# Splitting expert weights on GpSimd: the next head's scaling is placed between high and low part, one unit later

**Trace summary.** The page is one execution under the profiler, slowest core; times in us unless marked ns, Lnnn a source line. Parts: engine busy times, 40 slices in busy tenths (PEclk is TensorE's granted clock), DMA queues, the critical chain, the costliest instruction groups (busy, mean ns, idle before and its releaser), DMA issues.

```text
span 2229.8 us, 37495 instructions
## 1 busy us (share of the span) xinstructions
PE 2068.3 (93%) x11382; PEld 1634.1 (73%) x11382; DVE 1524.3 (68%) x4369; ACT 1441.0 (65%) x3755; POOL 1301.8 (58%) x1458
## 2 busy tenths in 40 slices
PE   7899999999999999897988999999999999797895
PEld 6677777777777776676766787887878877676774
DVE  7768686868686858475667667667676675555557
ACT  5768686868686868443444778667787676533344
POOL 4665464646464655566665547667676665556563
PEclk9999999999999999998999999999999999999997
DMA  4330020101010001533341101001010002433246
GB/s 148 131 110 30 1 30 1 30 1 30 1 29 1 20 1 36 164 99 84 99 155 52 39 10 39 29 20 48 11 39 30 1 20 89 139 90 91 96 152 216
DMA packets 59643, 134.40 MB, mean 60 GB/s; under 512 B 12916, under 2 KB 30996, under 8 KB 58424
## 3 DMA queue, kind: packets, MB, share of 16 engines
q1 hardware_dynamic: 41720, 94.68, 12.9%
q0 software_dynamic: 17728, 37.32, 6.6%
HBM read 83.59 MB, written 48.40 MB: 59 GB/s over the span
## 4 chain that ended last, share of the span: by engine, by line
PE 73%; DVE 11%; issue 5%; ACT 5%; another core or an unknown queue 4%; POOL 2%; DMA 1%; SPq 0%; ACTq 0%; DVEq 0%; POOLq 0%
PE bank L656 5%; PE bank L678 5%; PE bank L1574 5%; PE bank L638 5%; PE bank L1554 5%; PE bank L2285 5%; PE bank L623 3%; PE bank L624 3%; PE bank L1539 3%; PE bank L2259 2%; PE bank L1454 2%; PE bank L2261 2%; PE bank L1456 2%; PE bank L1455 2%
## 5 line engine op out<-in xcount | busy, mean ns | idle before, releaser
L1177 POOL TENSOR_TENSOR P<-P,rc 128x128 f32<-128x128 f32 (+3 forms) x512 | 354.3, 723 | 342.2 <-DVE rc L983 342.1
L975 DVE CUSTOM_DVE_ANT_0 P<-bank,tab 128x512 f32<-128x512 f32 (+3 forms) x512 | 241.6, 485 | 106.9 <-PE bank L624 101.3
L806 ACT ACTIVATE P<-P,mn 128x128 f32<-128x128 f32 (+3 forms) x512 | 281.7, 552 | 34.9 <-DVE mn L975 31.4
L817 ACT COPY PT<-bank 128x512 f32<-128x512 f32 (+1 forms) x384 | 194.0, 516 | 107.4 <-PE bank L638 98.1
L2025 POOL TENSOR_TENSOR rf<-rp 128x512 f32<-128x512 f32 x128 | 163.5, 1277 | 136.4 <-DVE rp L1866 125.7
L2032 POOL TENSOR_TENSOR q<-rf,q 128x512 fp32r<-128x512 f32 x128 | 162.8, 1294 | 127.2 <-ACT q L1676 126.3
L638 PE MATMUL bank<-cst,P 128*128 128x128 f32 x1280 | 207.9, 277 | 15.6 <-POOL P L1177 9.6
L2556 POOL DMA_INDIRECT yD<-Yf,place x142 | 144.0, 1014 | 126.9 <-ACT Yf L2363 96.9
L623 PE MATMUL bank<-q 128*128 128x512 f32 (+3 forms) x512 | 185.1, 373 | 19.7 <-DVE mn L975 11.1
L330 POOL DMA_INDIRECT Gf<-hD,idx x142 | 145.7, 1026 | 79.0 <-issue 37.5
L638 PEld LDWEIGHTS bank<-cst,P 128*128 128x128 f32 x1280 | 153.0, 141 | 43.6 <-POOL P L1177 13.0
(11 more groups left out here) (265 smaller groups left out, 5843.5 us busy)
## 6 DMA issues: line engine op xcount, KB each, us to landing
hD<-hh SPq DMA_DIRECT2D x16, 512.0 KB
yg<-yD SPq DMA_DIRECT2D x14, 512.0 KB, 4.4
X<-in_x SPq DMA_DIRECT2D x8, 512.0 KB, 4.6
stage<-in_w SPq DMA_DIRECT2D x8, 512.0 KB, 3.7
w1hD<-W1A SPq DMA_DIRECT2D x8, 512.0 KB
w1lD<-stage SPq DMA_DIRECT2D x8, 512.0 KB
rD<-xn SPq DMA_DIRECT2D x8, 512.0 KB
W1lf<-w1lD SPq DMA_DIRECT2D x1, 4096.0 KB, 13.3
```

The costliest lines, as they stand in the source:

```text
L806: i = e.activation(ps, ps, ACT.Exp, bias=mn[:, pb, t:t + 1], scale=-1.0, accum_out=rs[:, pb, t:t + 1])
L817: e.copy(PT[:, h % 2, PTO[cs[0]]:PTO[cs[0]] + w], bank[4 + n % 2][:, 0:w]).then_inc(q.a_pt, 1)
L975: e.tensor_tensor_reduce(out=P[:, pb, OFF[t]:OFF[t] + w], in0=score(h, t), in1=tab[:, 512 - w:512], scale=-SLOPES[h % 16], scalar=3e38, op ...
L1177: i = e.tensor_tensor(ps, ps, rc[:, h % 3, t:t + 1].broadcast_to([128, w]), ALU.mult)
```

**Timings so far.**

| what | value |
|---|---|
| median of 3 runs | 2237.47 us (2233.63 to 2238.89) |
| profiled execution | 2231.59 us, span in the trace 2229.8 us |
| granted TensorE clock, mean | 0.979 of full |
| TensorE matmul busy | 2068.3 us, 93% of the span |
| VectorE busy | 1524.3 us, 68% |
| ScalarE busy | 1441.0 us, 65% |
| GpSimd busy | 1301.8 us, 58% |
| chain that ended last | PE 73%, DVE 11%, issue 5%, ACT 5%, POOL 2% |

**Reference program.**

```python
# attention A, 16 heads of 64, causal with ALiBi
qkv = layernorm(x) @ w_qkv
q, k, v = split_heads(qkv)
attn = softmax(mask(q @ k.T * SCALE + rel * slope))
x = x + (attn @ v) @ w_out + b_out
...
# expert layer: 8 experts, top 2 of a gate
h = x * rsqrt(mean(x * x) + eps) * norm_w
t1 = einsum('td,efd->tef', h, mlp1_w) + mlp1_b
```

**Patch.** In the units 1 to 8 (before: 0 to 7), GpSimd now makes the high part of a weight, then scales head 2u+3 (the first head that the next unit consumes, scaled before at the start of the next unit), then makes the low part. VectorE's `norm_w1` also goes from units 0 to 7 to units 1 to 8. SyncE's program is the same.

```diff
 # VectorE
-                            if bt == 0 and hl:
-                                norm_w1(p, 0)
-                                norm_w1(p, 1)
+                            if 1 <= u <= E and hl:
+                                norm_w1(u - 1, 0)
+                                norm_w1(u - 1, 1)
 # GpSimd
-                    def split_w1(i):
-                        k = W1_ORDER[i]
-                        raw, H = stage[:].rearrange("p a b -> p (a b)"), W1h[:, k % W1_STAY]
+                    def w1_high(i):
                         e.wait_ge(v_w1, 2 * i + 2)
-                        e.tensor_copy(H, raw).then_inc(p_w1, 1)
+                        e.tensor_copy(W1h[:, W1_ORDER[i] % W1_STAY], stage[:].rearrange("p a b -> p (a b)")).then_inc(p_w1, 1)
+
+                    def w1_low(i):
+                        raw, H = stage[:].rearrange("p a b -> p (a b)"), W1h[:, W1_ORDER[i] % W1_STAY]
                         e.wait_ge(p_w1, 2 * i + 1)
                         e.tensor_tensor(raw.bitcast(F32R), raw, H.bitcast(F32), ALU.subtract).then_inc(p_w1, 1)
...
                     for u in range(NU):
                         bt, p = divmod(u, 8)
-                        scale(2 * u + 1)
+                        if not 2 <= u <= E + 1:
+                            scale(2 * u + 1)
...
-                        if bt == 0:
-                            split_w1(u)
+                        if 1 <= u <= E:
+                            w1_high(u - 1)
+                            scale(2 * u + 3)
+                            w1_low(u - 1)
```

**After the run.** The edit hardly moved the run time (+0.45%).

Over 18 runs the changed kernel took 2244.5 us (median, 2238.9 to 2252.35), the kernel before 2235.33 us in the runs beside it. The ratio is 1.0045, 95% interval 1.0033 to 1.0056: slower by 7 to 13 us, best estimate 10 us (0.0045 x 2235).

A forecast was written before the change was run, and what follows sets the result against it. The single buffer's round, about 14.8 us, was taken to bound the first units of attention A: seven intervals +9.1 us, unit 0 about -1.4 us, sum about +8 us; predicted 2246 us, range 2238 to 2254.

The forecast's parts named there:

- TensorE's wait for GpSimd, once a unit, should go: First units of attention A: TensorE's idle time for the next head's scaled probabilities, 1.43 us in one unit, should go.
- The scaling lengthens the round of the single buffer from 12.0 to 14.8 us: Loop of buffer `stage`: 2.7 us of scaling makes 12.0 us about 14.8, and a unit cannot be shorter.
- Seven intervals of 14.8 instead of 13.5 us cost 9.1 us: Between low parts in attention A: seven intervals grow from 13.5 to 14.8 us each, +9.1 us.
- The relief of unit 0: Unit 0 of attention A: it is relieved of a norm, about -1.4 us.
- Nothing later gives it back: After the first units of attention A: the loss of about 8 us stays, since TensorE bounds the units that follow.
- The way to the other side: First units: loop stays under a unit, TensorE's waits (1.4 us in eight units) go; about -12 us, 2225 us; faster: 0.08.

**Why the prediction was right: it followed the buffer and not only the engine.**

The forecast was 2246 us, 2238 to 2254, slower than before; measured were 2244.5 us against 2235.3 us before, ratio 1.0045.

The main cause. The raw expert weights pass one after the other through one buffer: norm on VectorE, high and low part on GpSimd, store, load of the next. Before, this round took about 12.0 us and a unit (the work on two heads) 12.6 or more, so it cost next to nothing. The change put the next head's scaling, 2.7 us of GpSimd, between the high and the low part, and with it into the round, which then took 14.6 us, longer than a unit. VectorE waited 15.9 us for the loads in place of 0.4 us, and TensorE in turn for VectorE: its wait for VectorE's maxima rose from 6.2 to 17.6 us. With a second buffer for the raw weights, and the same order on all engines, VectorE waited for no load and the kernel took 2223.6 us against 2234.0 us before (ratio 0.994, interval 0.9918 to 0.9962), where the change had 1.0045 (1.0033 to 1.0056). So it was the buffer's round that cost the time, and not the order of work.

Point by point:

- *TensorE's wait for GpSimd, once a unit, should go.* Right that it goes: 7.0 us in 5 waits became 0.4 us in one. Without the longer round the change is a gain, as the kernel with two buffers shows.
- *The scaling lengthens the round of the single buffer from 12.0 to 14.8 us, and a unit cannot be shorter than that.* Right (12.0 + 2.7 is 14.7; that changes nothing here); four of the seven rounds took 14.5 to 14.6 us. With the scaling between the parts but without the shift to units 1 to 8, the kernel was as slow (ratio 1.0039, 1.0022 to 1.0055), with VectorE 20.2 us in wait for loads.
- *Seven intervals of 14.8 instead of 13.5 us cost 9.1 us.* The mechanism held and the size was too small: the seven intervals from the first to the eighth weight measured 94.4 us with the shift alone and 108.5 us with the scaling in the round, 14.1 us more. The forecast took all seven at 14.8 us, and their mean was 15.5 us. One took 17.2 us because its store took 5.0 us to land instead of 2.6. The first took 15.8 us, and the last, 17.1 us, was set by the long unit 8 itself. The mean of 13.5 us before hid as much: with the shift alone six intervals took 12.6 to 13.2 us and the last 18.3, so it is the six that grew, by 15.3 us together.
- *The relief of unit 0 gives 1.4 us back.* Too small as well. With the shift alone the first scores that TensorE waits for at the end of unit 0 start at 58.16 us instead of 61.79, 3.6 us sooner, and the kernel gained about 3 us (ratio 0.9985, 0.9972 to 0.9998). Only the norm's 1.4 us had been counted. VectorE also lost time beside GpSimd's work on the weight: two instructions that split another weight took 2.13 us instead of 1.29, and a row tile's normalization took 1.55 us of the chain instead of 0.30. The two errors of size pulled against each other: -3 + 14 gives +11 us where 8 were forecast, and about 10 were measured. So the direction came from the mechanism, and that 2246 lies so near 2244.5 is in part luck.
- *Nothing later gives it back.* Right to the accuracy here: 9.6 us behind at the second residual of attention A, 11.2 us at its last (952.7 against 941.5 us), and about 10 us in the time.
- *The way to the other side: the round stays under a unit, and the change gains 12 us.* It did not stay under it: 14.6 us stood against units of 12.6 us. Its sum also took 1.4 us of TensorE's wait in each of eight units, while the trace of before has 7.0 us in five waits. With one transfer of the round issued earlier, which left the round at 13.8 us, the kernel still took 1.0017 (1.0002 to 1.0032) times the time of before. The gain itself was there to be had: with two buffers it was about 13 us (0.006 x 2235). The units then took about 11.3 us, so even the old round of 12.0 us would have been longer than a unit.

**What to carry to other kernels.**

Before you move work between two steps of another chain, write down every loop that the steps belong to, the loop of the buffer too: who fills it, who uses it, who stores it, and when it is refilled. Add up its round from the rows and compare it with the period of the unit; here 0.4 us of slack stood against 2.7 us of added work, and a reorder that was right for the engines became a loss. Compare the round also with the period that the unit will have once the change has removed its waits, here 11.3 us and not 12.6. If the round is the limit, a second buffer can turn the same reorder into a gain, as it did here, and issuing a transfer earlier that needs no free buffer shortens the round.

**What the runs showed of the hardware.**

After one idle stretch of TensorE its matmuls ran at a lower clock. The timeline of TensorE of the kernel after, the same form of matmul just before and just after a wait of 5.79 us:

```profile
100.07 0.28 PE L624 MATMUL bank<-q 128*128 128x256 f32 x1
...
112.81 0.58 PE L623 MATMUL bank<-q 128*128 128x256 f32 x1 [5.79 <-DVE mn L975]
113.19 0.42 PE L624 MATMUL bank<-q 128*128 128x256 f32 x1
```

The windows of the same kernel (stretch, its length, busy time of each engine, granted clock, DMA share, GB/s):

```profile
98.00:106.00 8.00, 7.16 (x47) 4.76 (x45) 6.00 (x14) 7.59 (x20) 6.54 (x7) 1.00 0.18 69
106.00:112.00 6.00, 1.02 (x9) 0.75 (x6) 1.39 (x2) 1.17 (x2) 0.00 (x0) 1.00 0.44 131
112.00:118.00 6.00, 5.19 (x15) 4.34 (x16) 3.29 (x12) 3.56 (x11) 5.91 (x6) 0.52 0.21 87
118.00:126.00 8.00, 8.00 (x47) 5.60 (x46) 5.95 (x16) 5.42 (x15) 3.82 (x6) 0.94 0.48 164
```

After 6 us in which TensorE was busy for 1.02, the granted clock was 0.52 in the next 6 us, close to the lower of its two levels, 1.2 instead of 2.4 GHz, and the matmul of 256 columns took 0.42 us instead of 0.28. From 64 to 140 us the mean was 0.93 in the changed kernel and 1.00 with two buffers. This slow stretch did not lengthen its round: VectorE still stood waiting for the next transfer at its end, though only for 0.33 us, as its timeline shows.

```profile
125.21 1.41 DVE L1012 SCALAR_TENSOR_TENSOR stage<-stage,nw,hh 128x512 f32<-128x512 f32 x2 [0.33 <-DMA hh<-w0D]
```

What the clock cost in the other stretches was not told apart.

Some of VectorE's instructions on SBUF became longer where GpSimd worked beside them. The copies of K, in VectorE's timeline of the kernel after:

```profile
90.52 1.32 DVE L960 CAST q<-q 64x512 fp32r<-64x512 f32 x2
...
102.55 2.27 DVE L960 CAST q<-q 64x512 fp32r<-64x512 f32 x2
```

Before, such a pair took 0.88 us at 78.26 us, with GpSimd idle beside it; the pair of 2.27 us ran while GpSimd scaled and added the bias, from 100.90 to 104.54 us. This does not explain the loss: with two buffers a pair also took 1.32 us (at 109.29 us), and that kernel was the fastest. In unit 0 of the kernel before, VectorE split another weight (L895, two instructions) while GpSimd made the first weight's high and low part: 2.13 us, from 50.28 us. In the kernel in which only the weights' norms and parts came one unit later it took 1.29 us, from 48.41 us.

One normalization of unit 0 on the chain that ended last, first of the kernel before, beside the low part (51.94 to 54.63 us), then with the shift alone:

```profile
53.23 1.55 DVE xn L921
```

```profile
50.84 0.30 DVE xn L921
```

The Trainium skill ("SBUF — State Buffer", section SBUF: two separate sides) says that VectorE, in some forms of its instructions, and GpSimd take a shared pair of ports in turns, each for a whole instruction. These rows agree with it; no run here isolates it. VectorE's subtraction L951, which has one input in a bank of PSUM, took 0.67 to 0.70 us each time in both kernels from 44 to 200 us, with GpSimd beside it or not.

The store of a low part landed in 2.6 us as a rule and once in 5.0 us. The DMA view of that stretch, 100.9 to 106.1 us of the kernel after (queue, kind: packets, MB, share), has a packet of the queue that is named for instructions:

```profile
q8 instruction: 1, 0.02, 2.2%
```

It is not a single case. In the traces of the six kernels, SyncE's next instruction behind such a store came 2.61 to 2.64 us after the store's issue in 38 cases and 2.8 to 5.0 us after it in nine; in one more, that instruction waited for something else. From 1.5 us before the store's issue to that instruction, each of the nine had such an instruction packet, and only two of the 38 had one. The slow store and the packet go together; that the packet delays the store is not shown, since no run moved it.
